# Gathers held back until the bias strip is loaded, and routing and leaf work moved forward

**Trace summary.** One profiled execution on the slowest core, in us unless ns is written; L12 is line 12 of the kernel. 1 busy time (PEld: TensorE's weight loads), 2 busy tenths in 40 slices (PEclk: granted clock), 3 DMA queues, 4 the chain that ended last, 5 costly groups with the idle time before them and its releaser, 6 DMA issues.

```text
span 194.3 us, 2618 instructions; the slowest of 8 cores (184.1 to 194.3 us)
## 1 busy us (share of the span) xinstructions
PE 147.7 (76%) x850; PEld 101.1 (52%) x850; DVE 102.0 (52%) x537; ACT 68.9 (35%) x194; POOL 63.7 (33%) x62
## 2 busy tenths in 40 slices
PE   5979100049969998869978889499769698987995
PEld 1244000015336696657866766378559454643694
DVE  2697000064798766959699396457500420943700
ACT  3453100021241643366266252726730043251800
POOL 3006100000700785688089943406400043002200
PEclk9999755555896579999999999969999999555699
DMA  4849999500799255849949998000000029960000
GB/s 98 208 92 243 303 318 341 202 2 0 225 293 289 89 170 178 323 151 318 296 134 312 248 295 272 0 0 2 2 0 3 0 36 376 285 201 0 0 14 17
DMA packets 7918, 30.77 MB, mean 158 GB/s; under 512 B 944, under 2 KB 4448, under 8 KB 4832
## 3 DMA queue, kind: packets, MB, share of 16 engines
q0 software_dynamic: 3456, 26.05, 41.9%
q1 hardware_dynamic: 3296, 3.17, 6.5%
q10 hardware_dynamic: 1152, 1.38, 3.2%
HBM read 30.44 MB, written 0.16 MB: 157 GB/s over the span
## 4 chain that ended last, share of the span: by engine, by line
PE 58%; DMA 18%; ACT 12%; DVE 6%; issue 3%; ACTq 1%; DVEq 0%
DMA strip<-bias_t 14%; PE ps L810 10%; PE ps L774 9%; ACT g L580 6%; PE ps L824 5%; PE ps L791 5%; PE ps L770 4%; PE ps L937 4%; PE ps L747 4%; PE ps L777 3%; DMA bias_t<-pt 2%; PE ps L666 2%; ACT pt L569 2%; DVE ps L371 2%; DMA acc<-in_x 2%
## 5 line engine op out<-in xcount | busy, mean ns | idle before, releaser
L216 POOL TENSOR_TENSOR g<-g,act_h 128x640 f32<-128x640 f32 x22 | 27.2, 1256 | 56.5 <-ACT act_h L585 37.4
L357 DVE CUSTOM_DVE_ANT_0 g<-g,ps 128x128 f32<-128x128 f32 x160 | 44.8, 341 | 0.0
L371 DVE CUSTOM_DVE_ANT_0 ps<-ps,strip 128x512 f32<-128x512 f32 x32 | 22.2, 696 | 42.4 <-PE ps L747 21.7
L198 POOL DMA_INDIRECT g<-in_w1b,idx x12 | 11.9, 995 | 59.2 <-DVE idx L331 57.5
L580 ACT ACTIVATE g<-g,act_h 128x128 f32<-128x128 f32 x72 | 22.2, 392 | 0.1
L774 PE MATMUL ps<-strip,cst 128*128 128x256 f32 x64 | 21.5, 466 | 0.0
L694 PE MATMUL ps<-bits,cbt 128*128 128x256 bf16 (+1 forms) x16 | 4.1, 389 | 22.3 <-DVE bits L325 22.1
L569 ACT ACTIVATE pt<-ps 128x512 f32<-128x512 f32 x16 | 9.5, 596 | 24.6 <-PE ps L774 23.8
L747 PE MATMUL ps<-ks,qs 32*128 32x512 f32 x32 | 17.1, 540 | 1.3 <-DVE maxes L371 1.3
L770 PE MATMUL ps<-qa,ks 32*128 32x256 f32 x64 | 17.7, 360 | 0.3 <-DVE qa L348 0.3
L357 DVE DVE_READ_ACCUMULATOR2_ANT hid<- 128x1 f32 x192 | 15.3, 80 | 0.0
(11 more groups left out here) (136 smaller groups left out, 233.0 us busy)
## 6 DMA issues: line engine op xcount, KB each, us to landing
strip<-bias_t SPq DMA_DIRECT2D x1, 2480.0 KB, 27.7
nodes<-in_nw ACTq DMA_DIRECT2D x1, 512.0 KB, 3.7
acc<-in_x SPq DMA_DIRECT2D x1, 256.0 KB, 3.0
wk_s<-in_wk ACTq DMA_DIRECT2D x1, 256.0 KB, 5.2
wq_s<-in_wq ACTq DMA_DIRECT2D x1, 256.0 KB, 5.6
g<-in_w1b,idx POOLq DMA_INDIRECT x12, 8.6
g<-in_w2b,idx POOLq DMA_INDIRECT x12, 9.8
cst<-in_cf SPq DMA_DIRECT2D x1, 130.0 KB, 3.1
```

The costliest lines, as they stand in the source:

```text
L198: pool.indirect_dma_start(out=buf[n % bufs][:], out_offset=None, in_=src[:, :], in_offset=bass.IndirectOffsetOnAxis(ap=idx[:, n:n + 1], ax ...
L216: G.tensor_tensor(w, w, act_h[:, n, first:first + count].unsqueeze(2).to_broadcast([P, count, P]), ALU.mult).then_inc(S["mul2"], 1)
L357: last = V.tensor_tensor_reduce(out=w[:, k, :], in0=w[:, k, :], in1=tokens, scale=1.0, scalar=g1[slot][:, LW * P + k:LW * P + k + 1], op0= ...
L371: V.tensor_tensor_reduce(out=b_, in0=b_, in1=strip[:, h, P * qt:P * qt + NS], scale=1.0, scalar=HIGHEST, op0=ALU.add, op1=ALU.min, accum_o ...
```

**Timings so far.**

| | before |
|---|---|
| time, median of 3 | 197.46 us (196.57 to 198.06) |
| the profiled execution | 196.14 us |
| span of its slowest core (core 7) | 194.3 us |
| PE busy | 147.7 us (76%) |
| DVE busy | 102.0 us (52%) |
| ACT busy | 68.9 us (35%) |
| POOL busy | 63.7 us (33%) |
| chain that ended last, largest shares | PE 58%, DMA 18%, ACT 12%, DVE 6% |

**Computes.**

```python
xn = layernorm(x)                                  # x: (4, 512, 128)
x + attention(xn) + ffn(xn)

def attention(x):                                  # 16 heads of 8
    q, k, v = split(x @ w_qkv.T)
    s = q @ k.T * 8 ** -0.5 + bias[bucket(j - i)]  # bias by relative position
    return softmax(s) @ v @ w_proj.T + b_proj

def ffn(x):                                        # a second normalization, then
    xn = (x - mean) / sqrt(std + 1e-5)             # four trees of depth 8, 256 leaves
    q, k, v = tree_q(xn), tree_k(xn), tree_v(xn)   # relu leaves
    y = xn + softmax(q @ k.T / sqrt(128)) @ v      # one head
    return y + tree_f(y)                           # gelu leaf

def tree(x):                                       # each token walks to its own leaf
    node = 0
    for _ in range(8):
        node = 2 * node + 1 + (x @ nw[node] + nb[node] > 0)
    leaf = node - 255
    h = act(x @ w1[leaf] + b1[leaf])               # 16 hidden units
    return h @ w2[leaf] + b2[leaf]
```

**Change tried.** GpSimd waits for the strip (semaphore d_u) before its first gather. ScalarE issues its loads without waiting for x. Ahead of the slots, VectorE and TensorE take the routing of k and the keys of the next groups before the units of the maxima, and the twelve leaf units that stood there go into the slots. The leaf units of q, k and v take 18 slots instead of 22, so f is routed ahead of slot 20 instead of slot 24; the leaf units of f go into slots 26 to 29, with y copied to PSUM, instead of standing after slots 31 and 39. In ScalarE's slots the fold's eviction and the maxima's come first, and in VectorE's and TensorE's slots some steps change places.

```diff
-LEAF_SLOTS = 22
-BEFORE = 12
+LEAF_SLOTS = 18
 ROUTE_AT = LEAF_SLOTS + 2
+LAST_HIDDEN_AT = ROUTE_AT + 6
...
 def leaf_units(s):
-    n = EARLY_TILES * LW - BEFORE
-    return [divmod(BEFORE + c, LW) for c in range(s * n // LEAF_SLOTS, (s + 1) * n // LEAF_SLOTS)] if s < LEAF_SLOTS else []
+    n = EARLY_TILES * LW
+    return [divmod(c, LW) for c in range(s * n // LEAF_SLOTS, (s + 1) * n // LEAF_SLOTS)] if s < LEAF_SLOTS else []
...
+            pool.wait_ge(S["d_u"], 16)
             for n in range(4):
                 fetch_in(n)
                 fetch_out(n)
...
             def slot(t):                              # VectorE
+                if t % PER_GROUP == PER_GROUP - 1 and t // PER_GROUP + 1 < NG:
+                    max_rest(t // PER_GROUP + 1)
                 if t + LEAD < UNITS:
                     row_max(t + LEAD)
-                if t % PER_GROUP == PER_GROUP - 1 and t // PER_GROUP + 1 < NG:
-                    max_rest(t // PER_GROUP + 1)
...
+            decide("k")
+            keys_rest(1)
             dve.wait_ge(S["zeroed"], 2)
             dve.wait_ge(S["d_u"], 16)
             row_max(0)
-            decide("k")
-            keys_rest(1)
+            keys_rest(2)
             row_max(1)
-            row_max(2)
-            keys_rest(2)
-            row_max(3)
             numbers("k")
             queries_rest(1)
             decide("v")
+            row_max(2)
+            keys_rest(3)
+            row_max(3)
             row_max(4)
-            leaf_in(0, 0, 4, quarter(XB, 0))
-            keys_rest(3)
-            row_max(5)
-            leaf_in(0, 4, 4, quarter(XB, 0))
-            row_max(6)
-            leaf_in(0, 8, 4, quarter(XB, 0))
             numbers("v")
-            for u in range(7, LEAD):
+            for u in range(5, LEAD):
                 row_max(u)
...
+            last_tokens = ps[:, HB, NQ:NS].rearrange("p (t c) -> p t c", c=P)
+            V.tensor_copy(last_tokens, y[:])
...
-            for t in range(ROUTE_AT, HALF_HEADS):
+            for t in range(ROUTE_AT, HALF_HEADS + PER_GROUP):
                 slot(t)
-            leaf_in(EARLY_TILES, 0, LW, y[:, 0, :])
-            leaf_in(EARLY_TILES + 1, 0, LW // 2, y[:, 1, :])
-            for t in range(HALF_HEADS, HALF_HEADS + PER_GROUP):
-                slot(t)
-            leaf_in(EARLY_TILES + 1, LW // 2, LW // 2, y[:, 1, :])
+                if 0 <= t - LAST_HIDDEN_AT < 2 * QT:
+                    i, part = divmod(t - LAST_HIDDEN_AT, 2)
+                    leaf_in(EARLY_TILES + i, part * LW // 2, LW // 2, last_tokens[:, i])
...
             A.activation(warm[:, 0:1], nc.const_aps.tensor(1.0, (P, 1), F32), ACT.Sqrt)
-            act.wait_ge(S["d_x"], 16)
             act.dma_start(nodes[:], nw).then_inc(S["d_n"], 16)
...
             def slot(t):                              # ScalarE
                 n = SCALED_IN.get(t)
+                if t in FOLD_OUT and t < ROUTE_AT:
+                    fold_out(FOLD_OUT[t])
+                if t % PER_GROUP == PER_GROUP - 1 and t // PER_GROUP + 1 < NG:
+                    max_high(t // PER_GROUP + 1)
...
+                if t % PER_GROUP == PER_GROUP - 2 and t // PER_GROUP + 1 < NG:
+                    max_copies(t // PER_GROUP + 1)
                 if t < HALF_HEADS:
                     exps(t)
-                if t % PER_GROUP == PER_GROUP - 2 and t // PER_GROUP + 1 < NG:
-                    max_copies(t // PER_GROUP + 1)
-                    max_high(t // PER_GROUP + 1)
...
-                if t in FOLD_OUT:
-                    fold_out(FOLD_OUT[t])
...
             scores(0)                                 # TensorE, ahead of the slots
+            follow("k")
+            keys(2)
             scores(1)
-            follow("k")
-            scores(2)
-            keys(2)
-            scores(3)
             numbers("k")
```

More of the change, by code:

```diff
@@ L400, in slot @@
                     row_max2(1)
-                if t == SCORES2_AT + 5:
+                if t == SCORES2_AT + 4:
                     dve.wait_ge(S["e2"], QT)
@@ L643, in _ @@
                 slot(t)
+            for t in range(ROUTE_AT, ROUTE_AT + 3):
+                if t in FOLD_OUT:
+                    fold_out(FOLD_OUT[t])
             fold_out(LAST_EARLY)
@@ L849, in slot @@
                     scores_t(t)
-                if t % PER_GROUP == PER_GROUP - 2 and t // PER_GROUP + 1 < NG:
-                    max_rows(t // PER_GROUP + 1)
                 g, step = divmod(t - PER_GROUP, PER_GROUP)
@@ L863, in slot @@
                     fold_rest(FOLD_REST[t])
+                if t % PER_GROUP == PER_GROUP - 2 and t // PER_GROUP + 1 < NG:
+                    max_rows(t // PER_GROUP + 1)
                 if t in FOLD_FIRST:
@@ L880, in _ @@
             logits("v", xn2T)
-            scores(4)
+            scores(2)
             pe.wait_ge(S["k_split"], 3)
             keys(3)
-            scores(5)
             follow("v")
-            scores(6)
+            scores(3)
+            scores(4)
             numbers("v")
```

**Effect.** Change in run time: -16.2%.

| | before | after |
|---|---|---|
| time, median of 4 runs each | 197.76 us | 165.92 us (165.04 to 166.33) |
| ratio | | 0.838, 95% interval 0.832 to 0.845 |
| span of the slowest core, profiled | 194.3 us (core 7) | 164.4 us (core 2) |
| span of the median core | 188.5 us | 161.8 us |

The kernel became 31.8 us faster.

The account below looks back on a forecast made before the run. The prediction took the kernel, where the change acts first, to be bound by one transfer, the strip, sharing DMA engines with early gathers. Its terms summed as 197.5 - 16 - 6 - 2 + 2 = 175.5 us; forecast 175 us, between 167 and 184.

Parts of the forecast that it names:

- The strip: Strip transfer shared with the first four gathers: about 10 us plus 2 us latency, landing near 23 us instead of 39.2, minus 16 us.
- The stretch before the first slot: From the strip's landing to the first slot, 20.8 us: twelve leaf units leave, k's routing runs during the strip, minus 6 us.
- The slots: Steps inside the slots: the prediction gave their new order no term; only late gathers were charged there, plus 2 us.
- Late gathers: Gathers start later and are needed sooner; a tile takes about 7 us at 300 GB/s, close to eighteen slots' demand: plus 2 us.
- Routing at slot 20: Last tree's routing moved from slot 24 to 20: neutral by itself, since slots put behind it cost TensorE the same.
- The tail: Second half of the last tile's leaf units (178.7 to 181 us) moves into earlier slots: minus 2 us.
- The other side: Strip slow by itself, landing near 39 us, gathers at 223 GB/s: near 203 us; chance 0.02 for slower by over 1%.

**Why the prediction was wrong.**

The forecast was 175 us, between 167 and 184; the kernel took 165.92. The direction and the first cause were right; a second cause of the same size was left out. In this section the old and the new order are compared in the changed kernel with its early leaf units spread over 22 slots instead of 18.

- **The strip: minus 16 us. Right in mechanism, too large.** The first gathers did hold the strip back: with GpSimd's wait added alone, the kernel before took 184.72 us instead of 197.68, 13.0 us less; with the wait taken from the changed kernel, that took 174.85 us instead of 165.92. The term took 10 us for the strip's bytes from its queue's share and 2 us of latency. Measured, the strip took 14.9 us on the median core of the changed kernel and landed at 27.75 us on the slowest, not at 23. The 10 us are the time for which the transfer needs all 16 engines, and it does not keep them busy: over the 15.33 us of the strip on that core their busy share was 0.65, which is 10.0 us, at 178 GB/s.
- **The stretch before the first slot: minus 6 us. Close.** From the strip's landing to the first slot the slowest core took 21.2 us before and 15.8 after. No run tested this part by itself; the kernel before with the early strip reached the first slot at 47.6 us on the median core, the changed kernel at 41.9.
- **The slots: nothing for their new order. This step failed.** The forecast counted slots and bytes and put the stretch of the slots at nothing, apart from 2 us lost to late gathers. The order of the steps inside the slots, which it did not price, is the second main cause: with the old order the changed kernel took 178.95 us, with the new order 163.50. From the first slot to y, 24 slots took 93.6 us and 80.7. In the trace of before the sign stood in TensorE's waits: it idled 12.7 us in that stretch, nearly all of it for short steps of ScalarE (the evictions, that is, copies of finished folds out of PSUM; copies of the maxima; the small attention's softmax), an engine only 35% busy. With the old order in the changed kernel it idled 11.6 us, with the new one 3.4.
- **Late gathers: plus 2 us. Not found.** The stretch to y took 91.8 us in the kernel before, with early and with late gathers.
- **Routing at slot 20: neutral. Nearly so, perhaps a loss.** With 22 leaf slots instead of 18, so with the last tree routed ahead of slot 24 as before, the kernel took 163.50 us instead of 165.92, a difference that the runs do not make certain; on the median core the earlier routing gained 2.2 us to y and lost 4.3 behind it.
- **The tail: minus 2 us from hidden leaf units. Not found.** From y to the end the median core took 35.4 us in the kernel before with the gathers' wait and 36.2 in the changed kernel with 22 leaf slots and the old slot order, with 16 slots behind the routing in both. What the slowest core gained there came with the clock, see the last section.
- **The other side: slower, near 203 us**, if the strip were slow by itself and the gathers starved the slots. The strip took 11.3 to 15.7 us where the gathers waited for it, and the late gathers cost the slots nothing.

The measured outcome, stated outright: most of the 31.8 us came from two causes of nearly equal size, the early strip and the order inside the slots. GpSimd's wait is worth 13.0 us when it is added alone to the kernel before. The order inside the slots is worth 15.4 us of time, 13.0 us in the span of the median core, when it is put back alone; 12.9 us lie between the first slot and y. There the old order made TensorE idle 8.2 us longer, about half of it by the evictions (4.0 us when they alone are put back). On six of the eight cores the clock fell too; one core on which it did not fall took 90.8 us to y instead of the median's 93.6. Step by step the medians are: 197.76, with the gathers' wait 184.72, with the loads, the new order ahead of the slots and the hidden leaf units 178.95, with the new slot order 163.50, and with 18 leaf slots 165.92. The parts of the third step were not separated, and the new slot order was not run as a whole in the kernel before.

**What to carry to other kernels.**

A bulk gather that is not yet needed can double the time of a smaller transfer that everything waits for; let the small one through first and check on all cores, for the slowest decides. On an engine that works in order, put the short eviction that another engine waits for ahead of the long step that must itself wait for that engine; a low busy share says nothing about how long others wait for it. Read such a move by the idle time of the engine that waits as well as by the time: the evictions alone were worth 4 us of TensorE's idle time in the kernel before and in the changed one, but in the kernel before only 1.7 us of that came out, with a lower clock, and the time alone would have shown no clear gain.

**What the hardware showed beyond that.**

**The strip is not slowed on every core.** In the profiled execution of the kernel before it took 26.4 to 27.9 us on seven cores and 15.3 us on core 5, with the same gathers in flight. In the changed kernel without the wait it took 24.9 to 27.8 us on cores 0, 3, 5 and 6, and 14.1 and 14.9 us on cores 2 and 4. The page "DMA: Bandwidth & Descriptors" of the Trainium skill (Queues, rings and completion order) says that each DMA engine takes turns between its queues, a packet at a time. The 24.9 to 27.8 us fit a strip that takes turns with the gathers; where it took 14.1 to 15.3 us it went through as if it were alone. What decides between the two was not found.

**TensorE's clock fell late on single cores before.** Windows of the kernel before, core 7 and then core 0, behind the last tree's routing:

```profile
160.00:165.00 5.00, 4.19 (x40) 2.46 (x30) 0.00 (x1) 1.70 (x5) 1.87 (x2) 1.00 0.99 370
165.00:170.00 5.00, 5.00 (x14) 3.30 (x14) 4.96 (x35) 1.38 (x4) 0.00 (x0) 0.57 0.99 282
170.00:175.00 5.00, 4.16 (x23) 2.13 (x25) 2.01 (x16) 2.83 (x5) 0.00 (x0) 0.50 0.63 198
```

```profile
160.00:165.00 5.00, 4.88 (x47) 2.90 (x38) 0.39 (x3) 2.09 (x6) 1.93 (x3) 1.00 0.98 360
165.00:170.00 5.00, 4.16 (x22) 2.67 (x22) 5.00 (x38) 2.75 (x7) 0.00 (x0) 1.00 0.98 271
```

Core 7 dropped from 2.4 to 1.2 GHz after a stretch in which TensorE had been busy 4.19 us of 5; core 0, with the same program, stayed at full speed. From y to the end core 7 took 42.1 us and core 0 34.5, so the slowest core paid 7.6 us. Core 5 of the same execution (42.2 us) and core 5 of the kernel with the gathers' wait alone (42.1 us) show it too; in the profiled execution of the changed kernel no core does, and none in that of the kernel before with the evictions first (at most 35.9 us). This is one reason why the span of the slowest core fell by more (29.9 us) than that of the median core (26.7 us). Which part of the change keeps the clock up there was not isolated.
